# Projections of a causal attention layer: three split fp32r products against one float32 matmul in two 64-column halves

### What does this kernel compute?

```python
# x: (1, 2048, 128) float32; Wq, Wk, Wv: (1024, 128); Wo: (128, 1024); 16 heads of 64
x = x + 0.5 * ffn(layernorm(x), w_up, w_down)      # ternary weights, d_ff = 512
a = layernorm(x)
q, k, v = (einsum('bnd,fd->bnf', a, W) for W in (Wq, Wk, Wv))   # then split into 16 heads
sim = 50 * tanh(einsum('bhid,bhjd->bhij', q, k) * 64 ** -0.5 / 50)
attn = softmax(where(causal, sim, lowest))
x = x + einsum('bnf,df->bnd', heads_joined(einsum('bhij,bhjd->bhid', attn, v)), Wo)
x = x + 0.5 * ffn(layernorm(x), w_up, w_down)
```

### What does the change do?

K and Q are each one float32 matmul per half of the 64-column halves (one head each) instead of three fp32r products over the whole array; V and the output projection, float32 before too, are cut into the same halves. `xah`, `xal`, `WTh`, `WTl`, the ScalarE copies that fed two of them and the VectorE subtractions go; `xaT` and `WT` are written by one VectorE copy each. The split of K and Q results into parts for the scores stays.

```diff
--- before.py
+++ after.py
@@ -79,8 +79,9 @@
 
     WT_JOB, XA3_JOB, XA2_JOB, XA1_JOB = 0, 1, 2, 6
     ORDER = list(reversed(range(CHUNKS)))
-    CHAIN = {"K": 1, "Q": 1, "WT": 1, "den": 3}
+    CHAIN = {"K": 1, "Q": 1, "den": 3}
     HIGH, LOW = 0, 1
+    HALVES = (slice(0, DH), slice(DH, P))
     PRODUCTS = ((LOW, HIGH), (HIGH, HIGH), (HIGH, LOW))
 
     SCALAR_HIGH = [i for i, e in enumerate(FIRST_JOBS) if e[1:3] in (("K", 3), ("Q", 3), ("K", 2))]
@@ -141,11 +142,7 @@
         OT = sb("OT", [P, 2, CH])
         raw_qkv = sb("raw_qkv", [P, 3, D])
         raw_o = sb("raw_o", [P, P])
-        WTh = sb("WTh", [P, 2, P], F32R)
-        WTl = sb("WTl", [P, 2, P], F32R)
-        WvT = sb("WvT", [P, P])
-        xah = sb("xah", [P, N], F32R)
-        xal = sb("xal", [P, N], F32R)
+        WT = sb("WT", [P, 3, P])
         WoT = sb("WoT", [P, D])
 
 
@@ -189,8 +186,6 @@
         dn_step = sem("dn_step")
         scale_ready = sem("scale_ready")
         xa_ready = sem("xa_ready")
-        xah_stored = sem("xah_stored")
-        xaT_stored = sem("xaT_stored")
         raw_loaded = sem("raw_loaded")
         raw_o_loaded = sem("raw_o_loaded")
         side_done = sem("side_done")
@@ -380,15 +375,15 @@
                 elif i_in > 1:
                     pe.wait_ge(side_taken, i_in - 1)
                 if kind in "KQ":
-                    w = slice("QK".index(kind), "QK".index(kind) + 1)
-                    pe.matmul(bank, WTh[:, w, :], xah[:, cols], start=True, stop=False)
-                    pe.matmul(bank, WTh[:, w, :], xal[:, cols], start=False, stop=False)
-                    last = pe.matmul(bank, WTl[:, w, :], xah[:, cols], start=False, stop=True)
+                    for half in HALVES:
+                        last = pe.matmul(bank[half, :], WT[:, "QKV".index(kind), half], xaT[:, cols],
+                                         start=True, stop=True)
                 elif kind == "V":
                     for t in range(TPC):
-                        a = CH * c + P * t
-                        last = pe.matmul(bank[:, P * t:P * (t + 1)], xaT[:, a:a + P], WvT[:, :],
-                                         start=True, stop=True)
+                        tokens = xaT[:, CH * c + P * t:CH * c + P * (t + 1)]
+                        for half in HALVES:
+                            last = pe.matmul(bank[half, P * t:P * (t + 1)], tokens[:, half],
+                                             WT[:, "QKV".index(kind), :], start=True, stop=True)
                 elif kind == "WT":
                     pe.wait_ge(raw_loaded, (pair + 1) * 48)
                     for i in range(3):
@@ -411,7 +406,8 @@
                                          start=True, stop=True)
                 elif kind == "out":
                     pe.wait_ge(normed, pair * CHUNKS + rank[c] + 1)
-                    last = pe.matmul(bank, WoT[:, :], OT[:, rank[c] % 2, :], start=True, stop=True)
+                    for half in HALVES:
+                        last = pe.matmul(bank[half, :], WoT[:, half], OT[:, rank[c] % 2, :], start=True, stop=True)
                 last.then_inc(side_done, 1)
 
             k_job = {c: next(i for i, e in enumerate(JOBS) if e[1:3] == ("K", c)) for c in range(CHUNKS)}
@@ -635,28 +631,17 @@
                 act.wait_ge(side_done, i + 1)
                 act.copy(T[:, HIGH, cols], side(i, True)).then_inc(high_copied, 1)
 
-            def store_xa(r):
-
-                i = next(i for i, e in enumerate(FIRST_JOBS) if e[1:3] == ("xa", ORDER[r]))
-                cols = slice(CH * ORDER[r], CH * (ORDER[r] + 1))
-                act.wait_ge(side_done, i + 1)
-                act.copy(xah[:, cols], side(i, True)).then_inc(xah_stored, 1)
-                act.copy(xaT[:, cols], side(i, True)).then_inc(xaT_stored, 1)
-
             roots(2, 1, tiles_of(0))
             normalise_xa(0)
             roots(3, 1, tiles_of(1))
             normalise_xa(1)
-            store_xa(0)
             roots(4, 1, tiles_of(2))
             normalise_xa(2)
-            store_xa(1)
             roots(5, 1, tiles_of(3))
             first_high(0)
             normalise_xa(3)
             first_high(1)
             first_high(2)
-            store_xa(2)
 
 
             def clamp(pair, u, fresh=False):
@@ -689,8 +674,6 @@
             clamp(0, 0, True)
             for s in range(ROT):
                 slot(0, s, True)
-                if s == 2:
-                    store_xa(3)
             with act.Fori(0, PAIRS - 1) as p:
                 for s in range(ROT, ROT + UNITS):
                     slot(p, s)
@@ -956,15 +939,9 @@
                     dve.tensor_copy(V[:, TPC * c:TPC * (c + 1), :].rearrange("p t f -> p (t f)"),
                                     bank).then_inc(side_taken, 1)
                 elif kind == "WT":
-                    qk = bank[:, 0:2 * P].rearrange("p (i f) -> p i f", i=2)
-                    dve.tensor_copy(WTh[:, :, :], qk).then_inc(vchain, 1)
-                    dve.tensor_copy(WvT[:, :], bank[:, 2 * P:3 * P])
-                    dve.wait_ge(vchain, chain + 1)
-                    dve.tensor_tensor(WTl[:, :, :], qk, WTh[:, :, :].bitcast(F32), ALU.subtract).then_inc(side_taken, 1)
+                    dve.tensor_copy(WT[:, :, :].rearrange("p i f -> p (i f)"), bank[:, 0:3 * P]).then_inc(side_taken, 1)
                 elif kind == "xa":
-                    dve.wait_ge(xah_stored, rank[c] + 1)
-                    dve.wait_ge(xaT_stored, rank[c] + 1)
-                    dve.tensor_tensor(xal[:, cols], bank, xah[:, cols].bitcast(F32), ALU.subtract).then_inc(side_taken, 1)
+                    dve.tensor_copy(xaT[:, cols], bank).then_inc(side_taken, 1)
                 elif kind == "fin":
                     x_c = X[:, TPC * c:TPC * (c + 1), :].rearrange("p t d -> p (t d)")
                     dve.tensor_tensor(x_c, bank, x_c, ALU.add).then_inc(side_taken, 1)
```

### What did one profiled run look like?

How to read it: one execution, slowest core, us unless ns; L and a number is a source line. 1 busy time by engine, 2 the same in 40 slices (tenths; PEclk the granted TensorE clock), 3 DMA queues, 4 the chain that set the end, 5 groups by cost and what they waited for, 6 DMA issues and landing times.

```text
span 782.4 us, 13366 instructions
## 1 busy us (share of the span) xinstructions
PE 722.2 (92%) x4170; PEld 376.1 (48%) x4170; DVE 590.0 (75%) x927; ACT 623.8 (80%) x782; POOL 269.5 (34%) x207
## 2 busy tenths in 40 slices
PE   2775899999999999999999999999999999998676
PEld 2553444554445455544554445444454554444354
DVE  5996577885778677867786768867786778568886
ACT  3747888879887988798879887888788978998752
POOL 3430242333343243424342343243324332435221
PEclk9886999999999999999999999999999999999865
DMA  3000000000000000000000000000000000000001
GB/s 94 0 11 0 1 1 15 2 1 1 13 0 0 0 13 0 0 0 3 10 0 0 3 10 0 0 3 10 0 0 3 0 0 0 1 0 1 0 1 54
DMA packets 9524, 4.97 MB, mean 6 GB/s; under 512 B 672, under 2 KB 9376, under 8 KB 9504
## 3 DMA queue, kind: packets, MB, share of 16 engines
q1 hardware_dynamic: 8832, 4.20, 2.0%
q10 hardware_dynamic: 672, 0.52, 0.2%
HBM read 3.67 MB, written 1.05 MB: 6 GB/s over the span
## 4 chain that ended last, share of the span: by engine, by line
PE 74%; DVE 11%; ACT 9%; issue 5%; DMA 1%; ACTq 0%; DVEq 0%; SPq 0%
PE psum L454 27%; PE psum L435 26%; ACT probs L679 5%; PE psum L390 4%; PE psum L414 4%; PE psum L410 4%; PE psum L384 3%; ACT clamped L668 2%; PE psum L386 2%; PE psum L385 2%; DVE Qs L860 1%; DVE hs L860 1%; DVE hs L859 1%; DVE X L887 1%; DVE stats L811 1%
## 5 line engine op out<-in xcount | busy, mean ns | idle before, releaser
L668 ACT ACTIVATE clamped<-psum 128x1024 f32<-128x1024 f32 (+1 forms) x320 | 286.9, 897 | 91.7 <-PE psum L435 68.3
L1007 DVE TENSOR_TENSOR psums<-psums,probs 128x1024 f32<-128x1024 f32 (+3 forms) x240 | 255.3, 1064 | 61.9 <-POOL psums L777 42.8
L679 ACT ACTIVATE probs<-clamped 128x1024 f32<-128x1024 f32 (+1 forms) x320 | 294.8, 922 | 0.0
L454 PE MATMUL psum<-probs,V 128*64 128x512 f32 (+3 forms) x1280 | 268.7, 541 | 0.0
L435 PE MATMUL psum<-Qs,K 64*128 64x512 f32 (+3 forms) x1920 | 242.1, 381 | 7.2 <-ACT clamped L668 7.0
L435 PEld LDWEIGHTS psum<-Qs,K 64*128 64x128 f32 x1920 | 158.3, 185 | 145.5 <-issue 70.3
L777 POOL TENSOR_TENSOR psums<-psums,probs 128x1024 f32<-128x1024 f32 x48 | 114.1, 2378 | 287.5 <-DVE psums L1007 246.2
L770 POOL TENSOR_TENSOR probs<-probs,causal 128x256 f32<-128x256 f32 x128 | 121.1, 951 | 141.3 <-ACT probs L679 141.2
L454 PEld LDWEIGHTS psum<-probs,V 128*64 128x64 f32 x1280 | 77.7, 136 | 137.1 <-issue 121.9
L930 DVE CAST Qs<-psum 128x512 fp32r<-128x512 f32 x31 | 21.4, 690 | 39.5 <-PE psum L386 39.5
L390 PE MATMUL psum<-WvT,xaT 128*128 128x128 f32 x256 | 37.1, 288 | 0.0
(11 more groups left out here) (117 smaller groups left out, 565.2 us busy)
## 6 DMA issues: line engine op xcount, KB each, us to landing
X<-in_L_attn_x_dram SPq DMA_DIRECT2D x4, 256.0 KB, 5.4
out_dram<-X SPq DMA_DIRECT2D x4, 256.0 KB, 2.4
raw_qkv<-in_L_attn_Wq_dram SPq DMA_DIRECT2D x8, 64.0 KB, 1.9
raw_qkv<-in_L_attn_Wk_dram SPq DMA_DIRECT2D x8, 64.0 KB, 1.9
raw_qkv<-in_L_attn_Wv_dram SPq DMA_DIRECT2D x8, 64.0 KB, 2.0
raw_o<-in_L_attn_Wo_dram SPq DMA_DIRECT2D x8, 64.0 KB, 1.9
w_up_nat<-in_L_ffn_w_up_dram ACTq DMA_DIRECT2D x1, 256.0 KB, 4.1
w_dn_nat<-in_L_ffn_w_down_dram ACTq DMA_DIRECT2D x1, 256.0 KB, 5.1
```

Of the source, the lines that this page charges most:

```text
L454: last = pe.matmul(o, V[:, jt, DH * a:DH * (a + 1)], probs[:, u % PBUF, a, off:CH], start=first, stop=last_one)
L668: act.activation(clamped[:, u % 2, :, off:CH], S(u % 2)[:, :, off:CH], ACT.Tanh, scale=SCALE / SOFTCLAMP).then_inc(clamp_done, 1)
L679: act.activation(probs[:, u % PBUF, :, off:CH], clamped[:, u % 2, :, off:CH], ACT.Exp, scale=SOFTCLAMP).then_inc(exp_done, 1)
L1007: dve.tensor_tensor(total, total, new, ALU.add).then_inc(summed, 1)
```

### How fast was the old version?

| what | value |
|---|---|
| profiled execution | 784.14 us, its span 782.4 us |
| PE (matmul) busy | 722.2 us, 92% |
| PEld (weight load) busy | 376.1 us, 48% |
| DVE busy | 590.0 us, 75% |
| ACT busy | 623.8 us, 80% |
| POOL busy | 269.5 us, 34% |
| 200 to 600 us: PE, ACT busy; granted clock | 398.0 us, 340.0 us; 1.00 |
| 0 to 60, 60 to 122, 700 to 782 us: granted clock | 0.88, 0.87, 0.78 |
| chain that ended last | PE 74%, DVE 11%, ACT 9% |
| tanh L668, mean of 320 | 897 ns |
| exponential L679, mean of 320 | 922 ns |
| weight load of 64 columns, L454, mean of 1280 | 136 ns |
| first K/Q matmul L384: idle before it, ended by `xal` L967 | 3.7 us |

### Faster or slower?

Run time went down by 1.6%.

The changed kernel takes 773.13 us, the median of four runs (770.71 to 774.82), against 785.77 us; the ratio is 0.984, 95% interval 0.9816 to 0.9863. That is 12.6 us less by the medians. The runs of the changed kernel lie in two groups, 770.71 and 771.57 with a mean granted clock of 0.963, and 774.70 and 774.82 with 0.959; the profiled one (774.82 us, span 773.1) is of the second.

What follows compares the result with a forecast made beforehand. TensorE was taken to bound the kernel where the change acts, with ScalarE close behind. 785.7 us less 8 for TensorE's projections and 2 for the lead-in gave about 776 us, range 767 to 787.

Steps and rivals of the forecast that it cites:

- half-width float32 jobs run at the pace of the attends and save a change of tiling: TensorE projections: four half-width instructions take at most 0.94 us, nearer 0.86 without another tiling change, estimated at 0.1 to 0.2.
- K and Q: K and Q projections on TensorE: up to 0.07 us saved in each of 64 jobs, 4 us.
- V's size: V projections on TensorE: 16 half-width instructions take about 1.0 us, saving about 0.1 us in 32 jobs, 3 us.
- The rival: V's 16 weight loads don't hide: 2.2 us against 1.09, about 811 us in all; slower by over 0.5% had 0.11.
- TensorE's total saving: K, Q, V and output projections together: TensorE saves 10 to 13 us.
- How much of it shows: Two thirds of TensorE's saving, 8 us, shows in the total, because ScalarE takes over the limit in full-width stretches.
- The lead-in: Before the attention: the projection waited 3.7 us for x's low part; one copy replacing two and a subtraction gives 2 us.

### Why was the prediction right, and which of its sizes were off?

The prediction was 776 us, range 767 to 787, from 8 us in TensorE's loop and 2 us in the lead-in. The kernel took 773.13 us against 785.77, ratio 0.984 (0.9816 to 0.9863). Two causes carry the gain, each shown by a run, and they are of about the same size. In the loop over the head pairs (5.3 us in its seven periods) the projections now run in the same 64-column halves of the array as the attends (attention times V) behind them, so that changes of the array's tiling fall away. V and output carry most of it: with these two alone cut into halves the loop gained 0.54 of its 0.76 us a pair. In the lead-in (6.2 us) the copies of the transposed input on ScalarE, and the subtraction that waited for them on VectorE, are gone. With all four projections in full width and nothing else put back, the kernel took 786.72 us; with only the old copies and the subtraction put back, 779.78 us.

- **That half-width float32 jobs run at the pace of the attends and save a change of tiling: right.** An output projection and the two attends behind it went from 2.92 to 2.72 us, 0.06 us of that in the attends themselves. The Trainium skill, page "TensorEngine Tiling (Array Packing)", section "Key Properties", says that switching the tiling mode drains TensorE. The traces agree that a switch costs time: with all projections in full width, a K projection took 1.05 us behind scores in row halves and 0.96 behind a full-width V projection, and a V projection 1.09 us ahead of attends and 0.99 ahead of a full-width K. Such changes add up to the 0.20 us. Whether a drain is all of it, or also a weight load that cannot run ahead, no run tells apart.
- **K and Q: off.** They were to save up to 0.07 us a job, read from one job of 0.93 us. Over five pairs the eight K and Q jobs took 7.17 us a pair before and 7.22 after, 0.90 us each both times; only the attends behind them are 0.05 us shorter. Against full-width float32 (1.05 us) the halves do save 0.15 us a job, which is what makes one float32 matmul as cheap as three fp32r products.
- **V's size: off.** It was to save 0.1 us a job. It took 0.92 us against 1.09 where attends follow, so 0.17 us of its own and 0.05 in the attends behind it. The rival, that its 16 small weight loads would be exposed at 0.137 us each, fell: the 16 loads and matmuls fit in those 0.92 us.
- **TensorE's total saving: right in size.** 10 to 13 us were forecast. With a quarter of each exponential left out, so that ScalarE held TensorE up less, the changed kernel's pair took 78.32 us against 80.06 for the kernel before, 1.74 us less, or 12.2 us in seven periods. The items missed in opposite ways: nothing from K and Q themselves, more from V and from the attends behind all projections.
- **How much of it shows: too high.** Two thirds was a guess. The pair went from 80.66 to 79.90 us, 0.76 of 1.74 us, 44%, so 5.3 us and not 8. ScalarE swallows the rest: in the stretches of full-width units (a tanh and an exponential each) it runs without a gap at 2.06 us a unit, and TensorE waits inside its score jobs, 29.77 us of them in a pair of the changed kernel against 28.19 with the lighter exponentials. The Trainium skill, page "Perfetto Trace Analysis", section "Identifying the Most-Contended Engine", says that the busy share of the matmuls is not a good measure of how close a kernel is to its roofline. The traces agree that the share misleads: it was over 99% from 200 to 600 us both before and after, with those waits in it.
- **The lead-in: the term most mis-sized.** It was 2 us, and measured 6.2 us: from the first transpose of the attention's input to the first Wo transpose took 57.18 us and now takes 51.01. I had priced only the wait of the first projections for the low part, 3.7 us, which is the sum of two waits, 0.60 and 3.13 us. About 1.7 us came from there. The rest lay in ScalarE's order of work. The input comes in four chunks, and each unit of the attention needs a tanh and an exponential; ScalarE copied the third chunk right ahead of the first tanh (1.5 us with the wait), and the fourth in the middle of the first units, where it stood 2.13 us for the transposes and copied for 1.0 us, so that the tanh behind came 3 us later. In the kernels with the copies the stage took 57.2 to 57.4 us, in those without 50.2 to 51.3 us, whatever their matmuls.

The two errors, 2.7 us too much in the loop and 4.2 us too little in the lead-in, partly cancel; that the total came so close is luck.

### What carries over to other kernels?

Look at the tiling of the jobs that stand next to each other on TensorE: a job recut into the tiling of its neighbour can be shorter, and the neighbour too, with the same arithmetic; here that turned float32 projections from slower than three fp32r products (1.05 against 0.90 us) into equal ones (0.90), with attends behind them that are 0.05 us shorter. Before you count a saving on an engine that reads 99% busy, ask in which stretches the second engine runs without a gap, since there nothing is gained (here 56% was lost so). And price the removal of a small copy by what it stands in front of in its engine's order, not by its own length: 1 us of copies held up ScalarE for 3.

### What did the runs show of the hardware that I had not expected?

- Weight loads of 64 columns for V, each shown with 0.136 us, are almost wholly hidden: 16 of them with 16 matmuls of 128 columns in 0.92 us, shorter than 8 full-width ones in 1.09.
- The start of the lead-in moves from run to run. The first transpose of the attention's input came between 59.7 and 62.7 us in the eight profiles, although nearly the same work lies ahead of it. In the three profiles in which it came after 62 us the granted clock had been 0.50 to 0.66 from 50 to 55 us (0.50 is the 1.2 GHz level), in the five in which it came before 61 us 0.78 to 0.91. Why the clock differed there is open. So stages of a run with a changing clock are best compared by the distance between two marks in it, as above.
